# Attention scores reduced in 1024-column pieces from three shared PSUM pairs, one query unit ahead, with the causal squares cleared on GpSimd

### Which function is being tuned?

```python
# causal, 4 query heads to a key head; softmax with its own maximum
scores = jnp.einsum('bhqd,bhkd->bhqk', q, k) * scale
scores = jnp.where(causal[None, None], scores, jnp.finfo(scores.dtype).min)
attn = jnp.einsum('bhqk,bhkd->bqhd', jax.nn.softmax(scores, axis=-1), v)
...
# ring: maximum m of each query over each block of 128 keys, subtracted from that block alone
m = jnp.max(s_blk, axis=-1, keepdims=True)
e = jnp.exp(s_blk - m)
num = num + jnp.einsum('bhqk,bhkd->bhqd', e, v_blk)
den = den + jnp.sum(e, axis=-1, keepdims=True)
```

### What was edited?

Score chunks become pieces of two heads in two neighbouring banks, mostly 2x512 columns: 32 in a ring unit, 20 in a causal one, where the diagonal squares of four query tiles share a piece that a 512-wide mask opens. Banks 0 to 5 make three pairs that score pieces and exps take in turn, in the order in which a plan made at build time issues them. Scores run one unit and 8 or 12 pieces ahead and not two units. The second pass has no mask matmul: GpSimd clears the squares above the diagonal in e_t before the values are weighed. In ring the last five operations on the maxima move to GpSimd. The values are read from v_all with no copy, and the loops over sequences are unrolled. Lines that only follow from these are left out below.

```diff
+def score_pieces(causal):
+    out = []
+    for pair in range(HPG // 2):
+        if causal:
+            out += [(pair, [(qt, qt * P, P, True) for qt in range(4 * i, 4 * i + 4)]) for i in range(2)]
+            out += [(pair, [(qt, 0, CH, False)]) for qt in range(4, TPB)]
+            out += [(pair, [(3, 0, 3 * P, False)]), (pair, [(7, CH, 3 * P, False)])]
+            out += [(pair, [(2, 0, 2 * P, False), (6, CH, 2 * P, False)]),
+                    (pair, [(1, 0, P, False), (5, CH, P, False)])]
+        else:
+            out += [(pair, [(qt, c * CH, CH, False)]) for qt in range(TPB) for c in range(CPB)]
+    return out
+def max_column(blocks):
+    row = [0 if diagonal else (2 if k0 >= CH else 1) for _, k0, _, diagonal in blocks]
+    at = [TPB * r + x[0] for r, x in zip(row, blocks)]
+    return at[0], (at[1] - at[0] if len(at) > 1 else 1)
+def score_plan(causal, pieces, ksteps, early, units):
+    n_s, n_k = len(pieces), len(ksteps)
+    cost_s = [2 * sum(x[2] for x in blocks) * 1.05 + 130 for _, blocks in pieces]
+    cost_e = [2 * (CH - (max(0, kt * P - h * CH) if causal else 0)) * 0.84 + 100 for h, kt in ksteps for _ in range(2)]
+    done_by, slots, last, n_slot = {}, {}, {}, 0
+    def place(kind, n):
+        nonlocal n_slot
+        slot = n_slot % 3
+        n_slot += 1
+        before = last.get(slot)
+        slots[kind, n] = (slot, before[1] + 1 if before and before[0] == "score" else 0,
+                          before[1] + 1 if before and before[0] == "exp" else 0)
+        last[slot] = (kind, n)
+    for n in range(n_s + early):
+        place("score", n)
+    for u in range(units):
+        first = (u + 1) * n_s + early
+        spent_s = spent_e = 0.0
+        n = first
+        for k in range(n_k):
+            for p in range(2):
+                place("exp", 2 * (u * n_k + k) + p)
+                spent_e += cost_e[2 * k + p]
+                start = n
+                while n < first + n_s and spent_s + cost_s[n % n_s] / 2 <= spent_e / sum(cost_e) * sum(cost_s):
+                    spent_s += cost_s[n % n_s]
+                    n += 1
+                if (k, p) == (n_k - 1, 1):
+                    n = first + n_s
+                done_by[u, k, p] = (min(start, units * n_s), min(n, units * n_s))
+                for m in range(*done_by[u, k, p]):
+                    place("score", m)
+    return done_by, slots
...
-        mask_s = sb("mask_s", [P, P], BF16)
-        mask_t = sb("mask_t", [P, P], BF16)
+        mask_s = sb("mask_s", [P, CH], BF16)
...
+            U = GROUPS * B
+            pieces = score_pieces(causal)
+            NS = len(pieces)
+            EARLY = 8 if causal else 12
+            M_AT = 8 if causal else 12
+            done_by, slots = score_plan(causal, pieces, ksteps, EARLY, U)
...
+            MISC, PV = 6, 7
...
-            def score_pe(pe, b, g, n, first=False):
-                qt, s, c = chunks[n]
-                v = GROUPS * b + g
-                if n == 0:
+            def heads_of(g, pair, j):
+                head = HPG * g + 2 * pair + j
+                return head, g if causal else head
+            def score_pe(pe, n):
+                u, (pair, blocks) = n // NS, pieces[n % NS]
+                b, g = divmod(u, GROUPS)
+                if n % NS == 0:
                     pe.wait_ge(stack_in[g], 6 * 16 * (b + 1))
-                if not (first and n < 2):
-                    pe.wait_ge(score_free, v * NC + n - 1)
-                head = HPG * g + s
-                w = min(CH, (qt + 1) * P - c * CH) if causal else CH
-                diag = causal and qt // 4 == c
-                ins = pe.matmul(psum[:, n % 2, 0:w], q_stack[0:SROWS, head, qt * P:(qt + 1) * P],
-                                k_stack[0:SROWS, g if causal else head, c * CH:c * CH + w], start=True, stop=not diag)
-                if diag:
-                    ins = pe.matmul(psum[:, n % 2, w - P:w], ident_b[:, :], mask_s[:, :], start=False, stop=True)
+                slot, reduced, taken = slots["score", n]
+                if reduced:
+                    pe.wait_ge(score_free, reduced)
+                if taken:
+                    pe.wait_ge(e_ready, taken)
+                diagonal = blocks[0][3]
+                if diagonal:
+                    for j in range(2):
+                        pe.matmul(psum[:, 2 * slot + j, :], ident_b[:, :], mask_s[:, :], start=True, stop=False)
+                for i, (qt, k0, w, _) in enumerate(blocks):
+                    o0 = sum(x[2] for x in blocks[:i])
+                    for j in range(2):
+                        head, k_head = heads_of(g, pair, j)
+                        ins = pe.matmul(psum[:, 2 * slot + j, o0:o0 + w], q_stack[0:SROWS, head, qt * P:(qt + 1) * P],
+                                        k_stack[0:SROWS, k_head, k0:k0 + w], start=not diagonal,
+                                        stop=not diagonal or i == len(blocks) - 1)
                 ins.then_inc(score_full, 1)
...
+            def reduce_dve(dve, n):
+                u, (pair, blocks) = n // NS, pieces[n % NS]
+                slot = slots["score", n][0]
+                dve.wait_ge(score_full, n + 1)
+                if n % NS == 0 and u >= 2:
+                    dve.wait_ge(m_ready, u - 1)
+                w, m = blocks[0][2], len(blocks)
+                heads = slice(2 * pair, 2 * pair + 2)
+                if causal:
+                    first, step = max_column(blocks)
+                    dst = m_max[:, u % 2, 0:HPG * 3 * TPB].rearrange("p (s x) -> p s x", s=HPG)[:, heads, first:first + step * (m - 1) + 1:step]
+                else:
+                    qt, k0 = blocks[0][0], blocks[0][1]
+                    m, w = 4, P
+                    dst = m_max[:, u % 2, qt * HPG * TPB:(qt + 1) * HPG * TPB].rearrange("p (s x) -> p s x", s=HPG)[:, heads, k0 // P:k0 // P + 4]
+                src = psum[:, 2 * slot:2 * slot + 2, 0:m * w].rearrange("p s (m w) -> p s m w", w=w)
+                dve.tensor_reduce(dst, src, AX.X, ALU.max).then_inc(score_free, 1)
+            def maxima_dve(dve, v):
+                dve.wait_ge(score_free, (v + 1) * NS)
+                dve.wait_ge(mt_full, v)
+                dve.tensor_reduce(m_part[:, :, :, :, :].rearrange("p a b c d -> p (a b c d)")[:, 0:HPG * TPB],
+                                  m_max[:, v % 2, 0:HPG * 3 * TPB].rearrange("p (s x q) -> p s q x", s=HPG, x=3),
+                                  AX.X, ALU.max, negate=True).then_inc(m_ready, 1)
+            def maxima_pool(pool, v, link):
+                link.at(4 * v)
+                pool.wait_ge(score_free, (v + 1) * NS)
+                pool.wait_ge(mt_full, v)
+                rest = [m_rest[:, i, :] for i in range(2)]
+                part = [m_part[:, :, :, i, :] for i in range(3)]
+                as_parts = lambda a: a.rearrange("p (q s j) -> p q s j", q=TPB, s=HPG)
+                link(pool.tensor_scalar(rest[0], m_max[:, v % 2, :], -1.0, None, ALU.mult))
+                link(pool.tensor_copy(part[0], as_parts(rest[0])))
+                link(pool.tensor_tensor(as_parts(rest[1]), as_parts(rest[0]), part[0], ALU.subtract))
+                link(pool.tensor_copy(part[1], as_parts(rest[1])))
+                pool.tensor_tensor(part[2], as_parts(rest[1]), part[1], ALU.subtract).then_inc(m_ready, 1)
...
-            def load_v(pool, b, g):
-                src = v_flat[:, ds(b * v_seq, v_seq)].rearrange("p (t h d) -> p t h d", t=TPB, d=HD + 1)
-                pool.tensor_copy(v_unit[:, g, :, 0:hpu, :], src[:, :, g * hpu:(g + 1) * hpu, :]).then_inc(v_ready, 1)
...
+            def st_pe(pe, u, k, p):
+                b, g = divmod(u, GROUPS)
+                h, kt, off, _ = span(k)
+                slot, reduced, taken = slots["exp", 2 * (NK * u + k) + p]
+                if k == p == 0:
+                    pe.wait_ge(m_in[g], n_mdma * 16 * (b + 1))
+                if reduced:
+                    pe.wait_ge(score_free, reduced)
+                if taken:
+                    pe.wait_ge(e_ready, taken)
+                q0 = h * CH + off
+                for j in range(2):
+                    head, k_head = heads_of(g, p, j)
+                    ins = pe.matmul(psum[:, 2 * slot + j, off:CH], k_stack[0:rows, k_head, kt * P:(kt + 1) * P],
+                                    q_stack[0:rows, head, q0:(h + 1) * CH], start=True, stop=True)
+                ins.then_inc(st_full, 1)
...
+            def weigh(pe, u, k):
+                b, g = divmod(u, GROUPS)
+                h, kt, off, diag = span(k)
+                if kt == 0:
+                    pe.wait_ge(o_evac, CPB * u + h)
+                pe.wait_ge(e_ready, 2 * (u * NK + k) + 2)
+                if diag:
+                    pe.wait_ge(diag_done, diagonals(u * NK + k) + 1)
+                for s in range(HPG):
+                    head = g if causal else HPG * g + s
+                    v0 = b * v_seq + kt * v_stride + head * (HD + 1)
```

(168 more changed lines are left out.)

124 lines of the change are left out of this document (27 added, 97 removed).

### What does the profiler show before the change?

One profiled execution on the slowest core, in us unless ns is written; L12 is line 12 of the kernel. 1 busy time (PEld: TensorE's weight loads), 2 busy tenths in 40 slices (PEclk: granted clock), 3 DMA queues, 4 the chain that ended last, 5 costly groups with the idle time before them and its releaser, 6 DMA issues.

```text
span 3730.1 us, 55317 instructions
## 1 busy us (share of the span) xinstructions
PE 3174.2 (85%) x17784; PEld 1370.7 (37%) x17784; DVE 2550.3 (68%) x5187; ACT 1710.8 (46%) x2260; POOL 317.8 (9%) x327
## 2 busy tenths in 40 slices
PE   4599999989994788558999998999558999999996
PEld 1134434356661222213443435666411222222223
DVE  7677767445555999777777743555778888878843
ACT  1045555633323888104555563332102666666673
POOL 5200000000000233430000000000220000000001
PEclk8589999989996899668999998999766999999997
DMA  3300101000000000130100100000240110111000
GB/s 88 92 12 23 26 18 25 1 1 0 0 1 9 1 1 1 49 106 9 25 22 21 25 1 1 0 0 1 53 120 5 30 28 19 30 31 28 18 5 27
DMA packets 63560, 89.02 MB, mean 24 GB/s; under 512 B 11240, under 2 KB 38376, under 8 KB 62568
## 3 DMA queue, kind: packets, MB, share of 16 engines
q1 hardware_dynamic: 63320, 85.86, 9.3%
HBM read 59.87 MB, written 22.54 MB: 22 GB/s over the span
## 4 chain that ended last, share of the span: by engine, by line
PE 40%; DVE 11%; issue 5%; POOL 2%; ACT 2%; SPq 0%; DMA 0%; DVEq 0%; POOLq 0%; ACTq 0%
PE psum L394 11%; PE psum L461 10%; PE psum L488 7%; PE psum L732 6%; DVE m_max L528 4%; PE psum L721 3%; DVE m_max L526 3%; ACT e_t L619 1%; PE psum L427 1%; DVE q_stack L1254 1%; PE psum L397 1%; PE psum L202 1%; PE psum L492 1%; PE psum L903 1%; POOL work L348 0%
## 5 line engine op out<-in xcount | busy, mean ns | idle before, releaser
L619 ACT ACTIVATE e_t<-psum 128x1024 f32<-128x1024 f32 (+3 forms) x1280 | 1104.7, 897 | 711.0 <-PE psum L488 382.5
L394 PE MATMUL psum<-k_stack,q_stack 96*128 96x512 bf16 (+3 forms) x2560 | 884.9, 379 | 180.5 <-DMA k_stack<-k_dram 68.8
L526 DVE TENSOR_REDUCE m_max<-psum 128x1 f32<-128x512 f32 (+3 forms) x1536 | 792.5, 554 | 316.6 <-PE psum L394 173.8
L528 DVE TENSOR_REDUCE m_max<-psum 128x4 f32<-128x512 f32 x1024 | 650.2, 686 | 153.0 <-PE psum L394 146.0
L488 PE MATMUL psum<-q_stack,k_stack 120*128 120x512 bf16 (+4 forms) x2560 | 720.0, 353 | 30.8 <-issue 21.3
L394 PEld LDWEIGHTS psum<-k_stack,q_stack 96*128 96x128 bf16 x2560 | 225.4, 98 | 1018.1 <-DVE m_max L528 452.8
L461 PE MATMUL psum<-e_t,v_unit 128*9 128x512 f32 (+3 forms) x5120 | 593.0, 535 | 1.4 <-issue 0.7
L732 PE MATMUL psum<-h_t,k_stack 128*128 128x512 f32 x1024 | 466.1, 599 | 8.5 <-DVE e_t L820 8.5
L861 ACT ACTIVATE e_t<-psum 128x512 f32<-128x512 f32 x256 | 152.0, 597 | 497.6 <-PE psum L732 497.5
L820 DVE TENSOR_TENSOR e_t<-e_t,psum 128x512 f32<-128x512 f32 x256 | 175.4, 688 | 289.1 <-ACT e_t L861 287.5
L488 PEld LDWEIGHTS psum<-q_stack,k_stack 97*128 97x128 bf16 (+1 forms) x2560 | 243.2, 99 | 234.3 <-ACT e_t L619 72.7
(11 more groups left out here) (165 smaller groups left out, 2630.3 us busy)
## 6 DMA issues: line engine op xcount, KB each, us to landing
q_stack<-q_dram SPq DMA_DIRECT2D x144, 192.0 KB
q_dram<-q_parts SPq DMA_DIRECT2D x120, 128.0 KB, 2.3
k_stack<-k_dram SPq DMA_DIRECT2D x48, 192.0 KB
k_stack<-k_dram SPq DMA_DIRECT2D x96, 48.0 KB
k_stack<-in_w SPq DMA_DIRECT2D x2, 2048.0 KB, 13.8
k_dram<-k_parts SPq DMA_DIRECT2D x24, 128.0 KB
q_stack<-m_t SPq DMA_DIRECT2D x64, 48.0 KB
q_stack<-in_zero_rows SPq DMA_DIRECT2D x3, 768.0 KB
```

What stands on the lines that cost most here:

```text
L394: ins = pe.matmul(psum[:, n % 2, 0:w], q_stack[0:SROWS, head, qt * P:(qt + 1) * P], k_stack[0:SROWS, g if causal else head, c * CH:c * CH ...
L526: ins = dve.tensor_reduce(m_max[:, qt, s, c:c + 1], psum[:, n % 2, 0:w], AX.X, ALU.max)
L528: ins = dve.tensor_reduce(m_max[:, qt, s, 4 * c:4 * c + 4], psum[:, n % 2, :].rearrange("p (j k) -> p j k", k=P), AX.X, ALU.max)
L619: act.activation(e_t[:, k % 2, 2 * p:2 * p + 2, off:CH], psum[:, 3 + 2 * p:5 + 2 * p, off:CH], ACT.Exp).then_inc(e_ready, 1)
```

### How fast was the old version?

| | time |
|---|---|
| median of 3 runs | 3729.98 us |
| the profiled execution's own time | 3731.92 us |
| its span, first to last instruction | 3730.1 us |
| PE, DVE, ACT, POOL busy | 3174.2, 2550.3, 1710.8, 317.8 us |
| mean granted TensorE clock | 0.91 |
| ffn0: first pass of two units alone, then the steps | 130 to 208 us, 208 to 747 us |
| ffn1: the same | 1640 to 1703 us, 1703 to 2252 us |
| ring: the same | 2758 to 2853 us, 2853 to 3657 us |
| granted clock in the three first passes, and in the steps | 0.50, and 0.98 to 0.99 |
| a causal unit's last 24 exps with no chunks beside them | 23 us (21 in 20 us from 700 us on) |
| mean of a GpSimd copy of 128x72 and of 128x288 f32 | 252 ns and 432 ns (two stretches) |

### Faster or slower?

Change in run time: -3.5%.

The changed kernel takes 3599.32 us (median of four runs, 3598.40 to 3599.65) against 3729.18 us: a ratio of 0.9648, interval 0.9636 to 0.9660, or 130 us less. The range of the prediction held it; the forecast was 29 us too low.

What follows compares the result with a forecast made beforehand. It took TensorE's program order and VectorE together to pace the steps, VectorE alone the first passes. Ring's 41 us and 58 for each causal attention sum to 157 us, or 3573; it predicted 3570 us, range 3480 to 3680.

Steps and rivals of the forecast that it cites:

- the first passes: Scores run ahead before the first step: from two units to 1.4, about 33 us saved in each causal attention, 36 in ring.
- The causal steps: Causal attentions: a unit falls from 35 us to 33, so each attention, first pass included, gains about 58 us.
- a reduction's fixed cost: VectorE's reductions: about 150 ns plus 1.05 ns a column, so 1024 columns take about 1.23 us against 1.38.
- the feared queue behind GpSimd: Causal narrow steps: if the select takes 3 us, not 0.6, a unit takes 41 us, kernel near 3800; slower 0.11.
- Ring's steps: Ring: little expected; each second score piece waits for the pair the first exp holds, so a step again takes 3.1 us.
- The hand-over: Ring step's chain: about 0.25 us, beside fill 0.43, exp 1.02, the piece's fill 0.43 and values 0.98.
- The second score piece's fill: Ring step's chain: TensorE fills the piece after the wait for the first exp's pair, in 0.43 us.
- 1 us a unit for the maxima taken off VectorE: Ring: moving the maxima off VectorE takes 1 us off each unit, part of ring's gain of some 41 us.

### Why was the prediction right in sum and wrong on ring?

**Main cause.** The change took 130 us off (3729.2 to 3599.3, ratio 0.9648, interval 0.9636 to 0.9660) because the first passes fell from 231.7 to 120.7 us over the three attentions and the steps of the two causal ones from 1077.8 to 1001.9. The steps of ring, the attention without a mask, rose from 797.7 to 843.3 and took 46 us of that back.

That the sum came out is partly luck. The prediction's terms give 102 us off the first passes, 50 off the causal steps and 5 off ring's; measured were 111 and 76 off, and 46 added. The causal steps fell by 26 us more than it had, about what the loop over the sequences had cost there (some 25 us), a term that it put at nothing; this hid half of the 51 us that it missed in ring.

**The first passes (expected -33, -33 and -36 us; measured -33.7, -33.7 and -43.6).** Right. With the first pass put back to two units alone, the kernel took 3636 us and the three passes 168.9 us: 48 us of the 111 come from running 1.4 units and not two ahead of the first step (1.4 is the whole first unit and 8 of 20 or 12 of 32 pieces), 63 from the pieces of 1024 columns and the three pairs of banks that they take in turn. Those 63 are not the width of the reductions: with each piece reduced in two instructions of one bank, the first passes grew by only 5 us and the kernel to 3606.5. VectorE's starts show what is behind them: 27 reductions start from 2625.15 to 2654.56 us, one each 1.13 us though one lasts 1.22, so VectorE is not kept waiting. Before, two reductions of 512 columns took 1.39 us from start to start (2807.7 to 2845.3 us); two such instructions in a full queue start 0.60 us apart in the run with two instructions a piece, 1.20 together. So about 0.2 of the 0.26 us gained for 1024 columns are waits of VectorE that went. What two banks against three pairs, and the fewer hand-overs, each do to these waits was not separated.

The prediction took a reduction's fixed cost from the length of single ones, 150 ns. In a full queue it is less: 44 instructions more in ring's first pass cost 2.7 us, or 61 ns each. The Trainium skill, Vector Engine (DVE) Microarchitecture Reference, section 5.2, gives 1.0417 ns a column and about 75 ns an instruction after queue overlap; for 1024 columns that makes 1.14 us, an estimate from that page. The measured spacing of 1.13 us agrees.

**The causal steps (expected 33 us a unit, -58 us for each attention with its first pass).** Right in kind, a little small: a unit is 32.1 us ((500.8 - 1.4x23)/14.6), and each attention with its first pass became 69 to 74 us shorter. Putting the mask matmuls back in place of the GpSimd select cost 32 us: 35 in the steps of the two attentions, with 3 us less elsewhere. The select took 637 ns where 0.6 us had been forecast, so the feared queue behind GpSimd did not form. Of the other 22 and 19 us, about 14 and 11 are the loop over the sequences, which the change unrolled: twice in each attention TensorE stood still for 3.3 to 3.8 us at the loop's branch, and its granted clock was 0.50 right behind it where it had been 1.00, so that the four units at the turns took 36.9 to 38.5 us in the first of the two attentions where the plain ones took 34.1 to 34.4. The trace of the kernel before shows this; no run changed the loop alone. About 8 us of each attention's steps remain unassigned; neither the reductions' width nor halving the values in four of twelve steps moved them.

**Ring's steps (expected: the step again 3.1 us, ring -41 us).** This step failed. The mechanism was named rightly, that the second score piece waits for the pair that the first exp holds, but the step measured 3.30 us and ring's steps rose by 46 us, so ring as a whole gained nothing: from first reduction to last exp it took 895.6 us and then 897.6. Two terms were mis-sized. The hand-over, put at 0.25 us, is 0.31 in the timeline: 0.70 from the fill's start to the exp, 0.44 of it the fill, and 0.05 behind the exp. The second score piece's fill, put at 0.43, takes 0.54, because the value matmuls stand right behind it: the first of them starts 0.31 us behind the fill's last matmul, where the matmuls of a fill start 0.22 apart. It is 0.31 in the kernel before as well, and with the values in two halves, where TensorE does not wait, so it belongs to the change from fills to values and not to the stall. Together that is about 0.18 us too little in each of some 234 steps, 42 us.

The prediction's 1 us a unit for the maxima taken off VectorE, 13 us in its sum, does not show either: VectorE stands idle for 0.72 us in a plain step, and the wait that sets the step is the one for the exp. The loop had cost some 8 us in ring too, so that the 46 us are what is left after that gain.

The wait is general. Each fill waits for the reader of the piece three back. Two fills of 0.44 us lie between, and the value matmuls only where they stand in that window. With the values moved ahead of the second score piece the kernel took 3606.5 us: the wait passed to the next fill, behind a reduction, and a plain step became 3.44 us. With the values in two halves of 256 queries, one in every window, TensorE waited for nothing in such a step, the step fell to 3.04 us and the kernel to 3551.9. So the wait cost at least the 47 us by which ring's steps fell. By the starts of the matmuls it was 0.47 us a step, about 110 us; the halves pay some 0.2 us a step back, since each change between fills and values costs about 0.1. The 3.04 us are then TensorE's own order. Halves of two heads instead of all four took the wait away too, but each cost 0.96 us, as much as the whole, and the kernel took 3748.4 us.

**The rest (expected: nothing).** About 9 us were added ahead of the attentions, between them and behind them. No run explains it.

### What carries over to other kernels?

In a ring of buffers shared by two readers, look at each fill in program order and add up what stands between it and the fill that emptied last: the work that lies in that window must cover hand-over and reading, or the engine stalls, and moving one block of work only moves the stall. Spread the odd block over the windows, but keep together what runs side by side in the array, and count what each change between kinds of matmul costs, about 0.1 us here. When a pass runs ahead alone, how far ahead it starts is worth a run of its own: one constant was worth 37 us here, more than the wide instructions that gave the change its name. And look in the trace at what a loop costs where it goes round: two turns an attention were worth some 14, 11 and 8 us here, which the prediction had not counted.

### What did the runs show of the hardware?

Value matmuls whose outputs lie in different 32-partition strips run side by side: eight of four heads took 0.98 us, four of two heads 0.96. The Trainium skill, TensorEngine Tiling (Array Packing), Tiling Modes, says that such tiles work independently and that a change of tiling mode drains the engine. The trace agrees with the first by those two numbers. It agrees with the second so far as the first value matmul starts 0.31 us behind the last matmul of a fill, and a fill 0.31 behind the last value matmuls of 256 columns, where 0.22 and 0.20 lie between matmuls of one kind. The weight loads would account for it as well: one of about 0.09 us starts together with the first matmul behind such a change, and 0.2 us ahead of it between two fills.

GpSimd's select over 128x512 f32 took 637 ns. The negation of the maxima, 128x256 f32, took 294 ns on VectorE before and 850 ns on GpSimd after; in ring's first pass the chain of five such operations on GpSimd kept TensorE waiting 5.7 us once, where the chain on VectorE had kept it 2.7.
